# Attention behind a gated convolution: later gate reads, group statistics in one matmul, and another order for the last three turns

## The edit

Three things change. The two reads of the last group of gates move from ahead of the loop into its second turn (turn 4), and in the first turn the row of maxima is issued ahead of the last two stacks. The group statistics take one matmul with three columns in place of two: VectorE multiplies the means by a sign per channel into a third column of `mv`, and TensorE waits for that. The last three turns of TensorE get an order of their own; for the last three pairs VectorE adds bias and residual straight from the projection's bank, in place of ScalarE and GpSimd; in the turn before these VectorE's first transposition of `o_tok` stands ahead of the seventh maximum; and the last projection is split by image.

```diff
 LEAD = HEADS
+LATE = 3
 ROWS = HEADS * TILES
...
         bn6 = sb("bn6", [P, 6])
-        mv = sb("mv", [P, 2])
+        mv = sb("mv", [P, 3])
         gmv = sb("gmv", [P, 3])
...
             stack(ks, 1, 5, 1, 0, part=2)
-            sp.wait_ge(late_gate_in, 32)
-            gate_read(sp, 3, 0)
             sp.wait_ge(split_step, 15)
             part_write(2, 1)
-            gate_read(sp, 3, 1)
...
                     stack(ks, 1, 3, 2, slot(2), part=1)
+                if first_turn:
+                    maxima()
+                if has(2):
                     wait(sp, parts_out[2], 16 * (k + 2))
...
                     stack(ks, 1, 5, 1, slot(2), part=2)
-                if first_turn:
-                    maxima()
                 if has(3):
...
                     part_write(0, slot(3))
+                if k == LOOP_FROM + 1:
+                    sp.wait_ge(gate_out[1], 16)
+                    sp.wait_ge(late_gate_in, 32)
+                    for image in range(2):
+                        gate_read(sp, 3, image)
                 if has(-3):
-                    wait(sp, out_ready, k - 2)
-                    if isinstance(k, int):
-                        dst = out[2 * (k - 3):2 * (k - 2)].rearrange("i c n -> (i c) n")
+                    if k - 3 < PAIRS - LATE:
+                        wait(sp, out_ready, k - 2)
                     else:
-                        dst = out[bass.ds(2 * (k - 3), 2)].rearrange("i c n -> (i c) n")
-                    sp.dma_start(dst, at(xall, k - 3)).then_inc(stored, 16)
+                        sp.wait_ge(last_out_ready, k - 2 - (PAIRS - LATE))
+                    sp.dma_start(out[2 * (k - 3):2 * (k - 2)].rearrange("i c n -> (i c) n"), at(xall, k - 3)).then_inc(stored, 16)
                 if has(3):
...
             peeled(turn, range(LOOP_FROM, PAIRS + BEHIND))
-            sp.wait_ge(out_ready, PAIRS)
+            sp.wait_ge(last_out_ready, LATE)
             sp.dma_start(out[2 * (PAIRS - 1):2 * PAIRS].rearrange("i c n -> (i c) n"), xall[:, PAIRS - 1, :]).then_inc(stored, 16)
...
             def turn(k, slot, has, lap):
-                if has(-3):
+                if has(-3) and not (isinstance(k, int) and k - 3 >= PAIRS - LATE):
                     wait(pool, yo_ready, k - 2)
...
                         nc.scalar.copy(maxrow[:, slot(0), :], mt_psum[0:16, :]).then_inc(mrow_ready, 1)
-                    for image, turn_of, unit in ((0, PAIRS - 2, 6), (1, PAIRS - 1, 2)):
+                    for image, turn_of, unit in ((0, PAIRS - 2, 6), (1, PAIRS - 1, 3)):
                         if isinstance(k, int) and (k, u) == (turn_of, unit):
...
-                    if u == 5 and has(-2) and not (isinstance(k, int) and k - 2 == PAIRS - 1):
+                    if u == 5 and has(-2) and not (isinstance(k, int) and k - 2 >= PAIRS - LATE):
                         wait(act, y_ready, k - 1)
...
                         wait(dve, pv_done, sums)
-                        if image == 0:
+                        if image == 0 or isinstance(k, int) and k + d == PAIRS - 2:
                             dve.wait_ge(norm_step, steps)
...
+                def late_output(p):
+                    dve.wait_ge(y_ready, p + 1)
+                    nc.vector.scalar_tensor_tensor(xall[:, p, :], y_psum, pbias[:, 0:1], xall[:, p, :],
+                                                   ALU.add, ALU.add).then_inc(last_out_ready, 1)
+
                 for u in range(UNITS):
+                    if u == 6 and last(1):
+                        norm(0, -1)
                     if u == 4 and has(5):
...
                         gn_stats(1)
+                    if u == 5 and has(5):
+                        wait(dve, gn_stat, 2 * (k + 6))
+                        nc.vector.tensor_tensor(mv[:, 2:3], mv[:, 0:1], sign, ALU.mult).then_inc(signed_ready, 1)
                     if u == 4 and last(-1):
...
                             norm(i, -1, 0)
-                    if u == 7 and has(-1):
+                    if u == 4 and last(-1):
+                        late_output(PAIRS - 2)
+                    if u == 7 and has(-1) and not last(1):
                         norm(0, -1, 1 if last(-1) else None)
-
+                    if u == 7 and last(0):
+                        late_output(PAIRS - 3)
                     if u == 5 and last(-2):
-                        dve.wait_ge(y_ready, PAIRS)
-                        dve.wait_ge(out_ready, PAIRS - 1)
-                        nc.vector.scalar_tensor_tensor(xall[:, PAIRS - 1, :], y_psum, pbias[:, 0:1], xall[:, PAIRS - 1, :],
-                                                       ALU.add, ALU.add).then_inc(out_ready, 1)
+                        late_output(PAIRS - 1)
             pipeline(dve, turn)
...
-                def proj():
-
-                    wait(pe, norm_step, 4 * PAIRS + 4 if isinstance(k, int) and k == PAIRS + 1 else 4 * (k - 1))
-                    wait(pe, yo_ready, k - 2)
-                    for a in range(2):
+                def proj(images=(0, 1)):
+
+                    if isinstance(k, int) and k == PAIRS + 1:
+                        pe.wait_ge(norm_step, 4 * (k - 1) + 4 * images[0])
+                    else:
+                        wait(pe, norm_step, 4 * (k - 1))
+                    if isinstance(k, int) and k - 2 > PAIRS - LATE:
+                        pe.wait_ge(last_out_ready, k - 2 - (PAIRS - LATE))
+                    else:
+                        wait(pe, yo_ready, k - 2)
+                    for a in images:
                         for j in range(0, C, 32):
...
                                            start=True, stop=True)
-                    mm.then_inc(y_ready, 1)
+                    if images[-1] == 1:
+                        mm.then_inc(y_ready, 1)
...
                     wait(pe, vs_ready, k + 2)
-                    group_stats()
+                    wait(pe, signed_ready, k - 2)
+                    pe.matmul(gs_psum[:, 0:3], groupavg, mv[:, 0:3], start=True, stop=True).then_inc(gs_ready, 1)
...
+                if isinstance(k, int) and k == PAIRS - 1:
+                    st(0)
+                    st(1)
+                    pv(0)
+                    st(2)
+                    st(3)
+                    last_maxt(1)
+                    st(4)
+                    st(5)
+                    pv(1)
+                    st(6)
+                    proj()
+                    st(7)
+                    return
+                if isinstance(k, int) and k == PAIRS:
+                    st(0)
+                    st(1)
+                    pv(0)
+                    st(2)
+                    st(3)
+                    proj()
+                    pv(1)
+                    return
+                if isinstance(k, int) and k == PAIRS + 1:
+                    proj((0,))
+                    proj((1,))
+                    return
                 for u in range(UNITS):
...
                         st(u)
-                    if u == 0 and has(0) and not (isinstance(k, int) and k == PAIRS - 1):
+                    if u == 0 and has(0):
                         maxt()
-                    for image, turn_of, unit in ((0, PAIRS - 2, 6), (1, PAIRS - 1, 1)):
-                        if isinstance(k, int) and (k, u) == (turn_of, unit):
-                            last_maxt(image)
+                    if u == 6 and isinstance(k, int) and k == PAIRS - 2:
+                        last_maxt(0)
                     if u == 0 and has(3):
...
     w_all[C:P, 320:384] = qkv_w[2 * C:].T
-    vecs = np.zeros((P, 5), np.float32)
+    vecs = np.zeros((P, 6), np.float32)
+    vecs[:, 5] = 1 - 2 * (np.arange(P) % 2)
     vecs[:, 0] = qkv_b[:2 * C].reshape(2, HEADS, HD).transpose(0, 2, 1).reshape(-1)
```

More of the change, by code:

```diff
@@ L73, in program @@
         wall = sb("wall", [P, 448])
-        vec = sb("vec", [P, 5])
+        vec = sb("vec", [P, 6])
         ident = con[:, C_IDENT:C_IDENT + P]
@@ L113, in program @@
         yo = sb("yo", [P, RING, N])
-        b_qk, b_v, b_p, w_gn, b_gn = (vec[:, i:i + 1] for i in range(5))
+        b_qk, b_v, b_p, w_gn, b_gn, sign = (vec[:, i:i + 1] for i in range(6))
         w_qk = [wall[:, a * P:(a + 1) * P] for a in range(2)]
@@ L150, in program @@
         u_ready, x1_ready = sem("u_ready"), sem("x1_ready")
-        gn_stat, gn_var, gn_shift = sem("gn_stat"), sem("gn_var"), sem("gn_shift")
+        gn_stat, signed_ready, gn_var, gn_shift = sem("gn_stat"), sem("signed_ready"), sem("gn_var"), sem("gn_shift")
         gs_ready, xn_ready = sem("gs_ready"), sem("xn_ready")
@@ L164, in program @@
         sq_ready, posvar_ready, vareps_ready, rstd_ready, gn_scale, gn_mean = sem("sq_ready"), sem("posvar_ready"), sem("vareps_ready"), sem("rstd_ready"), sem("gn_scale"), sem("gn_mean")
-        yo_ready, out_ready = sem("yo_ready"), sem("out_ready")
+        yo_ready, out_ready, last_out_ready = sem("yo_ready"), sem("out_ready"), sem("last_out_ready")
         stored = sem("stored")
@@ L922, in aggregate @@
```

(6 more changed lines are left out.)

## The program it belongs to

```python
def L0_conv(x, w_c, w_s):
    y = mean(x, axis=(2, 3))
    y = conv1d_same(y, w_c)                      # 5 taps over the channels
    yc = sigmoid(x * y[:, :, None, None])
    sa_in = concat([mean(yc, axis=1, keepdims=True), max(yc, axis=1, keepdims=True)], axis=1)
    sa = sigmoid(conv2d_same(sa_in, w_s))        # 5 x 5
    return yc * sa + x

def L1_conv(x, gn_w, gn_b, qkv_w, qkv_b, proj_w, proj_b):
    b, c, h, w = x.shape                         # 32, 64, 16, 16
    xg = x.reshape(b, 32, 2, h, w)               # 32 groups of 2 channels
    mean = xg.mean(axis=(2, 3, 4), keepdims=True)
    var = ((xg - mean) ** 2).mean(axis=(2, 3, 4), keepdims=True)
    xn = ((xg - mean) * rsqrt(var + 1e-5)).reshape(b, c, h, w) * gn_w[None, :, None, None] + gn_b[None, :, None, None]
    q, k, v = split(einsum('bchw,oc->bohw', xn, qkv_w) + qkv_b[None, :, None, None], 3, axis=1)
    # each reshaped to (b, 4 heads, 16, 256 positions)
    attn = softmax(einsum('bndi,bndj->bnij', q, k) / sqrt(16), axis=-1)
    o = einsum('bnij,bndj->bndi', attn, v).reshape(b, c, h, w)
    return x + einsum('bchw,oc->bohw', o, proj_w) + proj_b[None, :, None, None]

out = L1_conv(L0_conv(x, w_c, w_s), ...)         # x: (32, 64, 16, 16) float32
```

## Where the time went without the edit

| | before |
|---|---|
| time, median of 3 runs | 175.06 us (174.47 to 175.3) |
| profiled execution: time / span | 175.1 us / 173.1 us |
| granted TensorE clock | 0.995 of full speed |
| TensorE (matmul) busy | 159.8 us (92%) |
| VectorE busy | 139.2 us (80%) |
| ScalarE busy | 122.2 us (71%) |
| GpSimd busy | 105.6 us (61%) |
| share of TensorE in the chain that ended last | 58% |
| share of DMA in that chain | 13% |

### Profiler output for the unedited kernel

The page is one execution under the profiler, slowest core; times in us unless marked ns, Lnnn a source line. Parts: engine busy times, 40 slices in busy tenths (PEclk is TensorE's granted clock), DMA queues, the critical chain, the costliest instruction groups (busy, mean ns, idle before and its releaser), DMA issues.

```text
span 173.1 us, 4702 instructions
## 1 busy us (share of the span) xinstructions
PE 159.8 (92%) x1531; PEld 103.9 (60%) x1535; DVE 139.2 (80%) x289; ACT 122.2 (71%) x259; POOL 105.6 (61%) x200
## 2 busy tenths in 40 slices
PE   6899999898999878999999999999999999998771
PEld 3568677676755545666757585766766654553220
DVE  1489679899789884989898998989897978877443
ACT  3357826596977675988787888979788965758750
POOL 8924184879897553888887888797857340101110
PEclk9999999999999999999999999999999999999997
DMA  5950366744677793264645646473545563210011
GB/s 140 315 203 4 135 170 184 204 146 118 184 216 196 218 233 127 69 187 125 201 132 195 179 159 183 122 209 124 183 152 187 162 203 82 74 35 1 31 34 61
DMA packets 19281, 25.45 MB, mean 147 GB/s; under 512 B 3568, under 2 KB 16336, under 8 KB 19264
## 3 DMA queue, kind: packets, MB, share of 16 engines
q1 hardware_dynamic: 18640, 24.89, 48.8%
q10 hardware_dynamic: 624, 0.34, 0.7%
HBM read 16.41 MB, written 8.15 MB: 142 GB/s over the span
## 4 chain that ended last, share of the span: by engine, by line
PE 58%; DMA 13%; POOL 11%; DVE 5%; SPq 4%; ACT 4%; issue 3%; POOLq 0%
PE quad L1622 14%; PE quad L1594 12%; PE quad L1608 12%; DMA qs<-maxrow 6%; PE quad L1650 5%; PE bank L1631 5%; DMA xall<-x 3%; POOL parts L443 3%; SPq L247 3%; POOL rest L437 3%; PE bank L1641 2%; DMA parts_dram<-parts 2%; ACT pt L865 2%; DMA ks<-parts_dram 2%; PE quad L1268 2%
## 5 line engine op out<-in xcount | busy, mean ns | idle before, releaser
L865 ACT ACTIVATE pt<-quad 128x512 f32<-128x512 f32 x108 | 61.4, 595 | 18.6 <-PE quad L1608 18.6
L1236 DVE TENSOR_REDUCE negmax<-quad 128x2 bf16<-128x512 f32 x96 | 62.1, 676 | 11.9 <-PE quad L1594 10.6
L1608 PE MATMUL quad<-qs,ks 97*128 97x256 bf16 x216 | 41.1, 272 | 4.3 <-DMA qs<-maxrow 2.4
L1594 PE MATMUL quad<-ks,qs 96*128 96x256 bf16 x192 | 37.0, 274 | 0.5 <-DMA ks<-parts_dram 0.2
L591 POOL TENSOR_TENSOR xall<-yo,xall 128x256 f32 (+1 forms) x15 | 10.9, 730 | 34.0 <-ACT yo L885 31.9
L1622 PE MATMUL quad<-pt,vs 128*32 128x256 f32 x448 | 29.7, 382 | 0.1
L1608 PEld LDWEIGHTS quad<-qs,ks 97*128 97x128 bf16 x216 | 19.6, 97 | 11.3 <-ACT pt L865 5.0
L1594 PEld LDWEIGHTS quad<-ks,qs 96*128 96x128 bf16 x192 | 15.8, 100 | 15.7 <-DVE negmax L1236 10.0
L437 POOL TENSOR_TENSOR rest<-z,parts 128x512 f32<-128x512 f32 x15 | 17.4, 1158 | 10.2 <-issue 4.3
L960 DVE TENSOR_REDUCE negmax<-quad 128x2 bf16<-128x512 f32 x32 | 20.7, 677 | 1.8 <-PE quad L1327 1.8
L1622 PEld LDWEIGHTS quad<-pt,vs 128*32 128x32 f32 x448 | 12.9, 109 | 10.8 <-ACT pt L865 2.8
(11 more groups left out here) (116 smaller groups left out, 274.4 us busy)
## 6 DMA issues: line engine op xcount, KB each, us to landing
parts_dram<-parts SPq DMA_DIRECT2D x46, 128.0 KB, 2.4
ks<-parts_dram SPq DMA_DIRECT2D x16, 192.0 KB, 3.1
qs<-parts_dram SPq DMA_DIRECT2D x15, 192.0 KB, 3.2
out<-xall SPq DMA_DIRECT2D x16, 128.0 KB, 2.3
qs<-parts_dram SPq DMA_DIRECT2D x15, 128.0 KB, 2.8
ks<-parts_dram SPq DMA_DIRECT2D x15, 128.0 KB, 2.8
gate<-gate_dram SPq DMA_DIRECT2D x6, 256.0 KB, 4.2
xall<-x SPq DMA_DIRECT2D x2, 512.0 KB, 5.9
```

Source lines behind the costliest of these rows:

```text
L865: nc.scalar.activation(pt[:, (u + LEAD) % UNITS, :, :].rearrange("p t n -> p (t n)"), st_bank[u % 2][:, :], ACT.Exp, scale=SCALE).then_inc ...
L1236: nc.vector.tensor_reduce(negmax[:, slot(1), columns], s_bank[u % 2][:, :].rearrange("p (t n) -> p t n", t=TILES), AX.X, ALU.max, negate=T ...
L1594: mm = pe.matmul(s_bank[u % 2][:, t * N:(t + 1) * N], qs[0:KQ, slot(1), h, a, t * P:(t + 1) * P], ks[0:KQ, slot(1), h, a, :], start=True, ...
L1608: mm = pe.matmul(st_bank[u % 2][:, t * N:(t + 1) * N], ks[0:KQ + 1, slot(d), h, a, t * P:(t + 1) * P], qs[0:KQ + 1, slot(d), h, a, :], sta ...
```

## Forecast, written ahead of the run

TensorE was taken to run almost without a gap after waiting for late SyncE data at the loop's start, VectorE close behind. Terms of -2.0, -0.4 and -0.3 us took 175.06 to 172.4 us, range 170.9 to 174.4 us.

## Measured

The edit cost 0.58% of the run time.

| | before | after |
|---|---|---|
| median | 175.12 us (172.66 to 177.58, 33 runs) | 175.55 us (173.95 to 177.59, 33 runs) |
| ratio to before | | 1.0058, 95% interval 1.0036 to 1.0081 |
| profiled execution: time / span | 175.1 / 173.1 us | 175.38 / 173.4 us |
| TensorE / VectorE busy | 159.8 / 139.2 us | 160.0 / 141.7 us |

The change made the kernel slower, by about 0.6% by the ratio and by 0.2% by the medians of all runs; 172.4 us, a gain, was forecast. Averages over the span hardly show the loss: TensorE's busy time is nearly the same, although its trace has 16 matmuls fewer (each float32 matmul of the statistics stands in the trace as two, and one goes in each of eight turns).

What follows compares the result with a forecast made beforehand.

Steps and rivals of the forecast that it cites:

- The statistics: Group statistics, eight turns from the loop on: dropped matmul gains 1.8 us at most, wait for VectorE's product eats most: -0.4 us.
- The strongest way to the other side: Product stalls TensorE 0.3 us in each of eight turns, gate reads delay a row 1 us: 176.0 us; slower 0.06.
- The gate reads and the earlier row: Start of the steady loop: first row of maxima leaves over 2 us earlier, TensorE's wait goes, gate reads hide: -2.0 us.
- The last turns: End of the kernel: product order only shifts ScalarE's idle time, last projection of 0.64 us is halved: -0.3 us.

## Afterwards

### Why the prediction was wrong

**The main cause of the outcome.** The new product of means and signs stands on VectorE behind the sixth maximum of a turn, and TensorE's statistics matmul waits for it. In each of eight turns TensorE stands still for about 0.4 us: a turn took 8.39 us with 7.97 us of TensorE's work, where before it took 7.96 us with 7.96 us of work. Over the turns 4 to 10 this costs 2.38 us on balance (in turn 3, the eighth, it takes part of the gain). The rest of the span gained 2.28 us up to turn 3 and from turn 14 on and lost 0.20 us in between, so the profiled execution became 0.3 us longer. With the two matmuls put back and everything else of the change kept, the kernel took 172.19 us; with the product moved ahead of the sixth maximum 171.94 us; the changed kernel took 175.55 us, the kernel before 175.12 us. So it is the place of the product, not its cost on VectorE.

**The statistics, forecast at -0.4 us: wrong, and the step that sank the forecast.** The statistics lost one of two matmuls per turn, set down as 0.22 us each, and the one left now waits for VectorE's product. The prediction said that this product "ends just as TensorE arrives, so most of the gain is eaten". Measured, the statistics cost about 3 us: the turns 3 to 10 took 66.85 us, and 64.14 us with the two matmuls put back; by the medians it is 3.4 us. Two things were wrong.

- The product ends late. It was taken for granted that the sixth maximum is early enough. But it starts only when TensorE has finished the scores of its unit, the sixth of the turn's eight, after 0.39 us of idle VectorE; it takes 0.69 us, the product 0.24 us, and TensorE starts 0.14 us behind it. From the end of those scores that is about 1.0 us (the records of maximum and product overlap a little); TensorE has three groups of 0.22 us, 0.66 us, to do meanwhile. The difference is the wait of nearly 0.4 us. The times of the maximum and of the three groups, and the idle VectorE, were in the profile of before: there the maximum ended at 84.54 us, while TensorE's statistics began at 84.47 us on the chain, so a product behind that maximum could not end as TensorE arrived.
- The gain was never there. Of the matmul left out, 0.22 us a turn were set down as a gain of up to 1.8 us. Where nothing waits for the product, a turn shrank from 7.96 to 7.91 us: 0.05 us, 0.4 us in all eight turns. The chain showed TensorE without a gap, but the scores that follow need the bank of the sixth maximum, and their weights loaded 0.05 us behind its end already in the kernel before. The matmul filled a wait that remains without it.

The strongest way to the other side that the prediction named began with this stall, at 0.3 us a turn; it measured about 0.4 us. Its second part was a later row of maxima delayed by 1 us by the moved gate reads. In the changed kernel no turn shows that; where the stall is absent, turn 5, right behind the gate reads, took 8.19 to 8.44 us instead of 7.96 us, with a wait of 0.3 to 0.6 us for its row. That the gate reads cause it is not shown. The two parts, 0.3 us in eight turns and 1 us, add up to 3.4 us, which from 172.4 us gives 175.8 us and not the 176.0 us that the prediction wrote.

**The gate reads and the earlier row, forecast at -2.0 us: right.** The first row of maxima of the loop was to leave earlier, with two gate reads taken out of the queue ahead of it, and TensorE's wait for it to go. Alone, on the kernel before, these edits gave 172.96 us against 174.97 us, -2.0 us by the medians (-1.2 us by the ratio of 0.993, interval 0.988 to 0.998), and turn 3 went from 10.10 to 7.96 us. The row left at 60.35 us instead of 62.03 us, and the wait of 2.2 us was gone. With the gate reads in turn 4, the turns 4 to 10 together took 0.13 us less than before, so on balance they hid.

**The last turns, forecast at -0.3 us: nearly the size, by luck and for another reason.** From turn 14 to the end the changed kernel took 23.12 us, 0.22 us less. The halved projection, on which the forecast rested, gave almost none of it: its four matmuls in the trace took 0.63 us, the eight 0.64 us. The gain is there before that projection: from turn 14's transposition of the maxima to its start the new order took 19.82 us, the old 20.02 us. The last exponential ended 0.2 us earlier within that stretch (17.09 us behind the start of that transposition, before 17.29 us), after ScalarE had one write of `yo`, 0.47 us, less to do ahead of it. Kernel before, chain at the end: this write, the last exponential, the last products.
```profile
162.60 0.47 ACT yo L885
...
166.45 0.61 ACT pt L865
...
167.10 1.11 PE quad L1622 x16
```
Kernel after, the last products, with turn 14's transposition at 150.28 us instead of 149.76 us:
```profile
167.42 1.11 PE quad L1635 x16
```
That this write is the reason is read from the traces, not tried by itself; the order of TensorE's work there changed too. The Trainium skill ("TensorEngine Tiling (Array Packing)", Key Properties) says that different tiles of the array can work in parallel; the two durations of the last projection, 0.64 and 0.63 us, agree with that, since the eight matmuls write four groups of 32 partitions and the four write two.

**The sum.** -2.0, -0.4 and -0.3 us made 172.4 us. With the statistics at their measured +3 us or so, the sum would have ended within 1 us of the kernel before. Without the late product the time would have come out near the forecast: 172.19 us with the two matmuls, 171.94 us with the product early.

### What to carry to other kernels

Before a small operation is put between two engines, add up the way from the last common point: when its engine gets to it, what stands ahead in that engine's order, its own time and the handing over, against the work that the waiting engine has meanwhile; a place one instruction earlier can be free where this one costs 0.4 us a turn. An engine without gaps in the chain of waits need not be the bound: look whether what follows an instruction could have started earlier, by the waits of its weight load, before its time is set down as a gain. And compare loop turns by one mark per turn: it shows at once which part of a change gained and which lost.

### What the runs showed of the hardware

- A VectorE multiplication of one element per partition took 0.158 to 0.160 us where it followed the aggregate (the VectorE instruction that writes means and variances), and, right behind a maximum that reads PSUM, 0.242 to 0.305 us in the changed kernel and 0.148 to 0.282 us in the kernel with the late product alone. In the turn shown its record overlaps the maximum's by 0.08 us (0.69 us from 82.18 us, the product from 82.79 us), so the longer record need not be longer work. The Trainium skill ("VectorE: DVE Perf Modes", The TRN2 errata — SBUF-src ops pay a fixed extra latency per instruction) gives (N+151)/0.96 ns for a float32 tensor_tensor add, found exact there at N = 512 and 2048; taken down to one element that is an estimate of 158 ns, with which the first place agrees, while the second is mostly longer.
- The matmul of the statistics with three columns took 0.12 us on the chain where it ran on without a wait (product early), and 0.35 us behind one (changed kernel). So its share of the chain depends on what precedes it: the one matmul behind a wait cost as much as the two of the kernel before, 0.12 and 0.22 us.
- Four float32 matmuls of the trace on two groups of 32 columns of the array took as long as eight on four, 0.63 and 0.64 us.
